# First pass of a graph kernel: four of eight node blocks per superchunk in split form

### What does this kernel compute?

```python
h = relu(layernorm(x))
x = x + (adj.T @ h) / adj.sum(axis=0)[:, None]        # first pass; an infinite inverse becomes 0
h = relu(layernorm(x))
x = x + relu(D1 (adj + I) D1 @ h @ W)                 # D from the row sums of adj
h = relu(layernorm(x))
x = x + relu(D2 (adj + I) D2 @ (h @ W2.T + b))
u = relu(layernorm(x))
for _ in range(3):                                    # the last u is not needed
    v = mlp_uv(adj @ u); u = mlp_vu(adj @ v)          # three linear layers each, leaky relu
x = x + v
```

### What was edited?

In superchunks two to four of pass 0, `SPLIT` goes from 3 to 4, so four blocks are multiplied as float32 matmuls of 129 columns and four as three split matmuls of 512 columns. VectorE's two operations per piece, ScalarE's copy of the split result and TensorE's column sums and transposes go from three blocks to four, with new places in PSUM. The first two kept loads are issued in the second superchunk instead of the first. The other six are issued in pass 1 at positions 13, 29, 45, 61, 77 and 93 of the stream, where they were at 4, 13, 22, 31, 40 and 49; each is still preceded, in SyncE's order, by the wait for the end of pass 0. The two chains of four small operations that invert the column sums become one chain of five, over both halves.

```diff
@@ -30,7 +30,7 @@
 H0_AT = SC * len(KEPT) - 5
 NODE = 2 * P
 FIRST = SC * KT
-SPLIT = 3
+SPLIT = TH
 SPLIT_COLS = SPLIT * P
 LN_EPS = 1e-5
 SLOPE = 0.01
@@ -103,14 +103,14 @@
         def nodes(s, j, a=0, b=P + 1):
 
 
-            at = s % 2 * 4 * BANK + (BANK if s > 0 and j == SPLIT else j * NODE)
+            at = s % 2 * 4 * BANK + j * NODE
             return ps[:, at + a:at + b]
 
         def node_sums(s, h):
 
+            if h == 0 and s > 0:
+                return nodes(s, SPLIT, P + 1, P + 1 + TH)
             at = s % 2 * 4 * BANK + h * TH * NODE
-            if h == 0 and s > 0:
-                return nodes(s, SPLIT, P, P + TH)
             return ps[:, at:at + TH * NODE].rearrange("p (q f) -> p q f", f=NODE)[:, :, P]
 
         def split_acc(s):
@@ -120,15 +120,11 @@
 
         def split_turned(s, q):
 
-            at = s % 2 * 4 * BANK
-            return ps[:, at + SPLIT_COLS:at + BANK] if q == SPLIT - 1 else nodes(s, SPLIT, NODE + q * P, NODE + (q + 1) * P)
+            at = (s % 2 * 4 + 1) * BANK
+            return ps[:, at + q * P:at + (q + 1) * P]
 
         def split_sum(s, q):
             return nodes(s, SPLIT, P + 1 + q, P + 2 + q)
-
-        def block_sum(s, h, q):
-
-            return (q + 1) % TH if h == 0 and s > 0 else q
 
         def tail(h, q=None):
             base = (6 + h) * BANK
@@ -173,7 +169,7 @@
         rstd_ready = sems("rstd_ready", 2)
         normed = sems("normed", 2)
         x_updated = sems("x_updated", 2)
-        inv_step = sems("inv_step", 2)
+        inv_step = sem("inv_step")
         turned = sems("turned", 2)
         relu_ready = sems("relu_ready", 2)
         norm_turned = sems("norm_turned", 2)
@@ -311,7 +307,7 @@
                         eng.wait_ge(row_summed, n - RING + 1)
                     eng.dma_start(ring[:, n % RING, :], adj[k * P:(k + 1) * P, s * WIDE:(s + 1) * WIDE])\
                        .then_inc(ring_landed[n % RING], 16)
-                    if s == 0 and k in KEPT:
+                    if s == 1 and k in KEPT:
                         load_kept(KEPT.index(k))
 
             def superchunk(G, p, s, steps):
@@ -319,9 +315,9 @@
                     first_pass(s)
                     return
                 for k in range(KT):
-                    if p == 1 and (s * KT + k) % 9 == 4 and len(KEPT) + (s * KT + k) // 9 < SC * len(KEPT):
+                    if p == 1 and (s * KT + k) % 16 == 13 and len(KEPT) + (s * KT + k) // 16 < SC * len(KEPT):
                         eng.wait_ge(pieces_used, FIRST)
-                        load_kept(len(KEPT) + (s * KT + k) // 9)
+                        load_kept(len(KEPT) + (s * KT + k) // 16)
                     if k in KEPT:
                         continue
                     m = STREAMED.index(k)
@@ -656,30 +652,31 @@
 
             def invert_col_sums(h, G, s):
 
+                if h == 1:
+                    return
                 eng.wait_ge(pieces_used, (G + 1) * PER)
-                if h == 0 and s > 0:
+                if s > 0:
                     eng.wait_ge(split_summed, s)
-                eng.reciprocal(inv_raw[:, h, :], node_sums(s, h)).then_inc(inv_step[h], 1)
-                eng.wait_ge(inv_step[h], 4 * G + 1)
-                eng.tensor_scalar(inv_cap[:, h, :], inv_raw[:, h, :], 3.4028234e38, -3.4028234e38,
-                                  ALU.min, ALU.max).then_inc(inv_step[h], 1)
-                eng.wait_ge(inv_step[h], 4 * G + 2)
-                eng.tensor_tensor(inv_fin[:, h, :], inv_raw[:, h, :], inv_cap[:, h, :], ALU.is_equal)\
-                   .then_inc(inv_step[h], 1)
-                eng.wait_ge(inv_step[h], 4 * G + 3)
-                eng.tensor_tensor(inv_deg[:, h, :], inv_fin[:, h, :], inv_cap[:, h, :], ALU.mult)\
-                   .then_inc(inv_step[h], 1)
+                for half in range(2):
+                    op = eng.reciprocal(inv_raw[:, half, :], node_sums(s, half))
+                op.then_inc(inv_step, 1)
+                raw, cap, fin, deg = (t[:, :, :].rearrange("p h q -> p (h q)") for t in (inv_raw, inv_cap, inv_fin, inv_deg))
+                eng.wait_ge(inv_step, 4 * G + 1)
+                eng.tensor_scalar(cap, raw, 3.4028234e38, -3.4028234e38, ALU.min, ALU.max).then_inc(inv_step, 1)
+                eng.wait_ge(inv_step, 4 * G + 2)
+                eng.tensor_tensor(fin, raw, cap, ALU.is_equal).then_inc(inv_step, 1)
+                eng.wait_ge(inv_step, 4 * G + 3)
+                eng.tensor_tensor(deg, fin, cap, ALU.mult).then_inc(inv_step, 1)
 
             def add_message(h, G, s):
 
-                eng.wait_ge(inv_step[h], 4 * G + 4)
+                eng.wait_ge(inv_step, 4 * G + 4)
                 t0 = tile0(G, s, h)
                 for q in range(TH):
                     xt = xs[:, bass.ds(t0 + q, 1), :].rearrange("p a f -> p (a f)")
-                    split = s > 0 and h == 0 and q < SPLIT
-                    at = block_sum(s, h, q)
+                    split = s > 0 and h == 0
                     op = eng.scalar_tensor_tensor(out=xt, in0=split_turned(s, q) if split else nodes(s, h * TH + q, 0, P),
-                                                  scalar=inv_deg[:, h, at:at + 1],
+                                                  scalar=inv_deg[:, h, q:q + 1],
                                                   in1=xt, op0=ALU.mult, op1=ALU.add)
                 op.then_inc(x_updated[h], 1)
 
@@ -900,7 +897,7 @@
                     first, last = k == 0, k == KT - 1
                     for j in range(SPLIT if s > 0 else 0, 2 * TH):
                         op = eng.matmul(nodes(s, j), ring[:, n % RING, j * P:(j + 1) * P], h0[:, k, :],
-                                        start=first and (j % 2 == 0 or s > 0 and j == SPLIT), stop=last,
+                                        start=first and j % 2 == 0, stop=last,
                                         skip_group_check=True)
                     if s > 0:
                         if first and s == 1:
```

### What did one profiled run look like?

One profiled execution on the slowest core, in us unless ns is written; L12 is line 12 of the kernel. 1 busy time (PEld: TensorE's weight loads), 2 busy tenths in 40 slices (PEclk: granted clock), 3 DMA queues, 4 the chain that ended last, 5 costly groups with the idle time before them and its releaser, 6 DMA issues.

```text
span 1585.7 us, 22896 instructions
## 1 busy us (share of the span) xinstructions
PE 1567.7 (99%) x7991; PEld 1335.1 (84%) x7991; DVE 1356.6 (86%) x1785; ACT 1232.6 (78%) x1616; POOL 129.5 (8%) x121
## 2 busy tenths in 40 slices
PE   7999999999999999999999999999999999999998
PEld 7999996888888888888888888888888888888886
DVE  5477779999999999988988888888898888988886
ACT  7766767778877787778887788887787877887775
POOL 2200131220602202000000000000000000000000
PEclk9999999999999999999999999999999999999999
DMA  9999979999899999999999999999999999999994
GB/s 367 341 324 312 313 276 409 356 326 341 293 344 333 314 348 330 339 328 324 329 335 327 322 333 324 332 332 326 324 324 333 329 334 322 327 327 328 350 353 136
DMA packets 149589, 518.03 MB, mean 327 GB/s; under 512 B 16208, under 2 KB 24400, under 8 KB 149472
## 3 DMA queue, kind: packets, MB, share of 16 engines
q1 hardware_dynamic: 141072, 512.03, 91.4%
q10 hardware_dynamic: 7920, 3.93, 0.8%
q0 software_dynamic: 480, 0.59, 0.1%
HBM read 514.40 MB, written 2.10 MB: 326 GB/s over the span
## 4 chain that ended last, share of the span: by engine, by line
PE 95%; DVE 3%; issue 1%; DMA 1%; ACT 0%; POOL 0%; SPq 0%; DVEq 0%; ACTq 0%; POOLq 0%
PE ps L946 25%; PE ps L933 24%; PE ps L936 24%; PE ps L902 11%; PE ps L1031 2%; DVE lo L653 2%; PE ps L1014 1%; PE ps L1013 1%; PE ps L1012 1%; PE ps L909 1%; PE ps L911 1%; PE ps L914 1%; PE ps L996 0%; DVE rows L580 0%; PE ps L975 0%
## 5 line engine op out<-in xcount | busy, mean ns | idle before, releaser
L653 DVE TENSOR_TENSOR lo<-ring,hi 128x1024 fp32r<-128x1024 f32 x840 | 1003.3, 1228 | 133.4 <-ACT hi L417 105.3
L417 ACT ACTIVATE hi<-ring 128x1024 fp32r<-128x1024 f32 x840 | 825.6, 1055 | 37.0 <-POOL ring L863 18.8
L933 PE MATMUL ps<-hi,h_lo 128*128 128x512 f32 x1792 | 560.3, 394 | 0.7 <-ACT hi L417 0.7
L946 PE MATMUL ps<-lo,h_hi 128*128 128x512 f32 x1792 | 554.1, 390 | 2.8 <-DVE lo L653 2.2
L936 PE MATMUL ps<-hi,h_hi 128*128 128x512 f32 x1792 | 552.6, 390 | 0.0
L946 PEld LDWEIGHTS ps<-lo,h_hi 128*128 128x128 f32 x1792 | 334.4, 188 | 78.9 <-DVE lo L653 10.1
L936 PEld LDWEIGHTS ps<-hi,h_hi 128*128 128x128 f32 x1792 | 336.4, 188 | 70.9
L933 PEld LDWEIGHTS ps<-hi,h_lo 128*128 128x128 f32 x1792 | 329.9, 188 | 64.7 <-ACT hi L417 1.1
L902 PE MATMUL ps<-kept,ring 128*128 128x129 f32 x1472 | 181.8, 277 | 8.9 <-ACT kept L362 8.9
L902 PEld LDWEIGHTS ps<-kept,ring 128*128 128x128 f32 x1472 | 179.4, 193 | 8.9 <-issue 8.9
L496 ACT ACTIVATE rows<-ps,mb 128x512 f32<-128x512 f32 x120 | 82.7, 690 | 132.7 <-PE ps L946 75.7
(11 more groups left out here) (99 smaller groups left out, 771.9 us busy)
## 6 DMA issues: line engine op xcount, KB each, us to landing
ring<-in_adj_t SPq DMA_DIRECT2D x840, 512.0 KB, 5.2
ring<-in_adj SPq DMA_DIRECT2D x128, 512.0 KB, 5.2
kept<-in_adj_t SPq DMA_DIRECT2D x8, 512.0 KB, 8.4
out<-xs ACTq DMA_DIRECT2D x8, 256.0 KB, 4.8
xs<-in_x ACTq DMA_DIRECT2D x7, 256.0 KB, 11.5
xs<-in_x SPq DMA_DIRECT2D x1, 256.0 KB, 3.6
mw<-in_L_gnn_uv_W POOLq DMA_DIRECT2D x3, 64.0 KB, 5.4
h_next<-in_L_gnn_vu_W POOLq DMA_DIRECT2D x2, 64.0 KB, 5.5
```

The lines of the kernel that those rows point to most:

```text
L417: eng.activation(hi[:, k % HI, :], piece_source(k, s, G), ACT.Copy).then_inc(hi_ready, 1)
L653: eng.tensor_tensor(lo[:, k % LO, :], piece_source(k, s, G), hi[:, k % HI, :].bitcast(F32), ALU.subtract).then_inc(lo_ready, 1)
L933: eng.matmul(acc(s % 2, h), b[:, k, :], hi[:, k % HI, h * BANK:(h + 1) * BANK], start=first, stop=False)
L946: op = eng.matmul(acc(s % 2, h), a[:, k, :], lo[:, k % LO, h * BANK:(h + 1) * BANK], start=False, stop=last)
```

### How long did it take before?

| what | value |
|---|---|
| profiled execution | 1587.52 us, span 1585.7 us |
| busy share PE / DVE / ACT / POOL | 99% / 86% / 78% / 8% |
| chain that ended last | PE 95%, DVE 3%, issue 1%, DMA 1% |
| granted TensorE clock | full in all 40 slices |
| DMA | 518.03 MB, mean 327 GB/s |
| DVE busy from 62 to 114 us (inside pass 0) | 38.76 of 52 us |
| DMA from 62 to 114 us | share 0.91, 321 GB/s |

### Did it help?

Change in run time: -0.23%.

The changed kernel takes 1583.82 us, median of 14 runs (1582.84 to 1584.44), beside 1587.45 us for the kernel before: ratio 0.9977, interval 0.9969 to 0.9984. It is 3.6 us faster; 5.5 us were forecast, with a range of 1577 to 1586.5 us. The profiled execution took 1584.42 us, span 1582.6 us.

What follows compares the result with a forecast made beforehand. TensorE was taken to set the pace in pass 0, with some room on VectorE, and transfers at the seam. Gains of 3 us (pieces) and 4 us (seam), less 1.5 us (VectorE), made 5.5 us: 1582 us, range 1577 to 1586.5.

Steps and rivals of the forecast that it cites:

- The pieces: Pass 0 pieces: 0.046 us gained on each of 96, 4.4 us, less 1.5 us for column sums and transposes, about 3 us.
- VectorE in the fourth superchunk: Fourth superchunk of pass 0: VectorE would need about 54 us against some 52 for TensorE, losing 1.5 us.
- The seam: Border from pass 0 to pass 1: moving the kept load from position 4 to 13 lets the ring fill, gaining 4 us.
- What split work takes back at the seam: Border to pass 1: VectorE uses some of the 3 to 5 us regained there for its extra work; no separate size.
- The slow side: Fourth superchunk into the seam: VectorE's 8 us more wholly on the path outweigh both gains, 1591 us; chance of slower 0.08.

### Why was the forecast near, and which step was off?

The main cause of the outcome is that the two halves of the change gain from the same stretch, the first superchunk of the second pass, and that VectorE, not TensorE, sets when that stretch starts and, once the ring of loads is full, how long it lasts. With the moved kept loads alone the kernel took 1582.58 us, 4.8 us faster than before; with the fourth split block (and the merged inversion chain) alone 1584.39 us, 3.0 us faster; with both 1583.82 us, 3.6 us faster. What the fourth block saves on TensorE in the first pass is lost at the seam, the border to the second pass, to VectorE's extra work: with 4 us of that work taken away in the fourth superchunk the kernel took 1580.46 us, 3.4 us less than the changed one. On top of the moved loads the fourth block brought nothing (1583.82 us with it, 1582.58 us without, though the runs overlap).

That 5.5 us of gain were forecast and 3.6 us came is in part luck, since two errors of opposite sign met. In the profile, counted from the first split matmul, the changed kernel is 3.67 us ahead in the end. Of these, 3.57 us were won inside the first pass, where the forecast had 1.5 us net, and 0.1 us at the seam and behind it, where it had 4 us.

- **The pieces: 4.4 us for one float32 matmul less and three wider split ones, less 1.5 us for column sums and transposes.** Right in mechanism, a little low. A piece went from 1.640 to 1.586 us, 0.054 us where 0.046 us were forecast: 5.1 us over 95 pieces. The column sums cost 0.32 us in each of the two superchunks that lie inside the first pass.
- **VectorE in the fourth superchunk: 1.5 us.** Inside the first pass it was less: one piece of 2.49 instead of 1.59 us, 0.9 us. So the first pass, from the first split matmul to that of its last piece, came out 3.57 us shorter (157.72 to 154.15 us). But the price of VectorE was put in the wrong place: it falls due at the seam.
- **The seam: 4 us from a full ring, added to the rest.** This is the step that failed. The mechanism is real: with the loads moved, 312 GB/s instead of 99 move from 221 to 231 us, and the loads alone bring the first superchunk of the second pass to its end 4.62 us sooner. But the forecast added them to the gain of the pieces. The first rounded piece (`hi`) of the new pass needs an identity added on GpSimd, behind the last degree power, behind VectorE's last degree sums. The last of those began at 223.33 us instead of 222.09 us, though TensorE was done 2.8 us sooner, and TensorE waited 1.96 us. Behind the seam VectorE is busy 9.9 of every 10 us from 231 to 281 us, so a later start is made up only by less work. Counted from the first split matmul, VectorE's first subtraction of the second pass starts at 156.33 us with the loads alone and at 156.99 us with the whole change, and up to the end of that superchunk VectorE is idle for 0.4 and 0.3 us. That both end it at 205.87 us the traces put down to the merged inversion chain: with it VectorE has 77 operations and 48.57 us of work in that stretch, with the two chains 80 operations and 49.13 us. The Trainium skill's "PSUM — Partial Sum Buffer", section "Engine vs sequencer instructions", says that the queues of ScalarE, VectorE and GpSimd are strict FIFO; the trace agrees, since with the first four additions put ahead of that degree power on GpSimd the wait went from 1.96 us to nothing and the kernel took 1581.81 us.
- **What split work takes back at the seam:** the forecast said that VectorE "uses some of it" and gave this no price of its own. Where the loads stay where they were, TensorE's wait is there as well (1.95 us) and costs nothing, because the ring is dry and SyncE takes up its loads when the first pass ends, 3.3 us sooner. A gain and a wait can hide in the same stall, which is why each half looked well alone.
- **The slow side, 1591 us, if VectorE's 8 us all lay on the path:** it did not come. In the first pass VectorE had 29.1 us of waiting for TensorE before its subtractions, of which 10.8 us are left.

Two small terms are left. The lead over the kernel before, counted from the first split matmul, shrinks in the changed profile from 4.62 us at the end of the first superchunk behind the seam to 3.69 us at the end of the fifth. With the kept loads nine positions apart, and so all but the first issued sooner, the time was the same (1584.12 us), so late loads are not the cause. Over the same stretch the two measured kernels with three split blocks and moved loads lose 0 to 0.14 us of their lead, the five with four blocks 0.5 to 0.9 us; why stayed open. The two kept loads moved out of the first superchunk were not tried by themselves; the first superchunk's end varies by 1.3 us between profiles of any form, more than such a term would show. Nor was the merged inversion chain: the 0.5 us that it takes from VectorE behind the seam is read from the traces.

### What carries over to other kernels?

Two changes that each remove a stall from the same seam are priced together: work out which engine is free last there after both, not what each saves against the kernel before. When an engine is made faster up to a stage boundary, follow the first operand of the next stage back through every queue that it passes, and compare that chain's time with the faster engine's end. A fixed order on a side engine can cost time even where the main engine shows no gap, when it delays an engine that fills the stretch behind: here moving four small additions ahead of one power on GpSimd was worth 2.0 us after the change, where TensorE had a gap, and 1.0 us by the medians (1.6 us by the ratios) with the kept loads alone moved, where it had none.

### What did the runs show of the hardware?

GpSimd's additions of 128x128 and VectorE's subtractions of 128x1024 slow each other (single durations, which are rough on GpSimd). Before, four additions ran at the seam while VectorE was idle and took 0.46 us each, and the four subtractions behind them, with no addition beside them, 1.22 or 1.23 us each. After, eight additions took 6.38 us together: the five up to the start of the first subtraction 0.45 or 0.46 us each, the three beside subtractions 1.44, 1.44 and 1.52 us. Of the seven subtractions there, three began about 0.4 us before an addition ended and took 1.48 to 1.51 us; the other four took 1.21 us. The Trainium skill's "SBUF — State Buffer", section "SBUF: two separate sides", says that VectorE with two SBUF inputs and a GpSimd operation that reads SBUF take turns on one port pair; these durations agree with that.

After a wait of TensorE the clock can fall, but need not. After the same gap of about 1.96 us the granted clock stayed at full (2.4 GHz) in the profiles of the changed kernel and of the kernel with the fourth split block alone. In that of the changed kernel with its kept loads nine positions apart it was 0.50 (1.2 GHz) from 228 to 230 us and full again from 231 us. Two matmuls of 512 columns then took 1.05 us instead of 0.63 us; timeline of that kernel:

```profile
...
225.66 0.71 PE L930 MATMUL ps<-hi,h_lo 128*128 128x512 f32 x2 [1.96 <-ACT hi L413]
...
228.19 1.05 PE L930 MATMUL ps<-hi,h_lo 128*128 128x512 f32 x2
...
230.65 0.63 PE L930 MATMUL ps<-hi,h_lo 128*128 128x512 f32 x2
...
```

Counted from the first split matmul, TensorE's fourth piece of the second pass came 1.4 us later than in the changed kernel, yet the first superchunk of the pass ended at 205.93 us, beside 205.87 us: one more sign that VectorE sets the pace there.

An idle time that the profile puts down to "issue" can be a wait for another engine. ScalarE's 7.97 us ahead of the first `hi` of the second pass is shown as "issue" in the changed kernel; with the four additions moved ahead on GpSimd it fell to 2.06 us, so most of it was the wait for GpSimd.
